# Adding the skip term D x of a Mamba-2 layer on PE, in the accumulation of y, instead of on POOL

**Profiler page.** How to read it: one execution, slowest core, us unless ns; L and a number is a source line. 1 busy time by engine, 2 the same in 40 slices (tenths; PEclk the granted TensorE clock), 3 DMA queues, 4 the chain that set the end, 5 groups by cost and what they waited for, 6 DMA issues and landing times. The chain is left out here.

```text
span 1328.5 us, 26200 instructions
## 1 busy us (share of the span) xinstructions
PE 1056.9 (80%) x6432; PEld 930.3 (70%) x6433; DVE 909.1 (68%) x2829; ACT 632.8 (48%) x1555; POOL 500.7 (38%) x519
## 2 busy tenths in 40 slices
PE   0599899699999699899799998019999999999200
PEld 0578788578788578788678787019888888899100
DVE  5767777667777667776667755637777777777386
ACT  2345555445454445554454544335555555555122
POOL 1033445233544233544234443433433334444243
PEclk9799999799999799999899999559999999999655
DMA  5001111001111001111000111663333333333593
GB/s 162 1 17 38 50 38 62 30 18 49 41 34 62 30 18 49 41 37 59 29 25 30 45 38 38 200 176 114 111 113 113 113 113 113 113 113 98 232 398 152
DMA packets 57182, 109.99 MB, mean 83 GB/s; under 512 B 10139, under 2 KB 38939, under 8 KB 55835
## 3 DMA queue, kind: packets, MB, share of 16 engines
q1 hardware_dynamic: 42739, 68.20, 16.6%
q0 software_dynamic: 13184, 36.32, 7.5%
q10 hardware_dynamic: 1152, 4.19, 0.8%
HBM read 61.68 MB, written 47.01 MB: 82 GB/s over the span
## 5 line engine op out<-in xcount | busy, mean ns | idle before, releaser
L1229 POOL DMA_INDIRECT y_rows<-yo,y_row x144 | 138.2, 959 | 212.1 <-ACT yo L1345 207.9
L1250 PE MATMUL bank<-we,xT 128*128 x864 | 178.9, 342 | 6.6 <-issue 3.2
L482 POOL DMA_INDIRECT x_rows<-x,sloti x128 | 144.3, 1127 | 93.0 <-DVE sloti L974 57.8
L1250 PEld LDWEIGHTS bank<-we,xT 128*128 128x128 f32 x864 | 137.0, 189 | 21.7 <-issue 11.3
L1250 PE MATMUL bank<-we,hTe 88*128 x864 | 137.9, 295 | 3.5 <-ACT hTe L1331 3.5
L757 ACT COPY hT<-bank 88x256 f32<-88x256 f32 x128 | 47.1, 368 | 179.1 <-PE bank L565 179.1
L573 PE MATMUL bank<-sdn,hT 88*128 88x256 f32 x512 | 132.3, 385 | 0.0
L1250 PEld LDWEIGHTS bank<-we,hTe 88*128 88x128 f32 x864 | 112.0, 189 | 5.5 <-issue 5.3
L510 PE MATMUL bank<-sup,x1T 128*128 128x352 f32 x512 | 114.1, 346 | 0.0
L885 DVE SCALAR_TENSOR_TENSOR xc<-raw,cw,xc 128x512 f32<-128x512 f32 x144 | 108.4, 753 | 5.1
L1443 DVE TENSOR_TENSOR hbe<-gse,bank 128x176 f32<-128x176 f32 x144 | 48.7, 338 | 83.9 <-ACT gse L1336 82.3
(11 more groups left out here) (220 smaller groups left out, 2622.7 us busy)
## 6 DMA issues: line engine op xcount, KB each, us to landing
xr<-x_rows SPq DMA_DIRECT2D x144, 133.0 KB, 2.1
ys<-y_rows SPq DMA_DIRECT2D x8, 2048.0 KB, 9.9
raw_e<-in_up SPq DMA_DIRECT2D x16, 352.0 KB
uTb<-in_uT SPq DMA_DIRECT2D x8, 512.0 KB, 4.0
ut<-in_u SPq DMA_DIRECT2D x32, 128.0 KB, 2.1
base<-acc SPq DMA_DIRECT2D x32, 128.0 KB, 1.7
xb<-base SPq DMA_DIRECT2D x8, 512.0 KB, 11.4
out_dram<-res_c ACTq DMA_DIRECT2D x8, 512.0 KB, 5.3
```

The costliest lines, as they stand in the source:

```text
L482: pool.indirect_dma_start(kept.x_rows, bass.IndirectOffsetOnAxis(ap=sloti[:, (c - 1) % 2, j:j + 1].bitcast(U32), axis=0), x1[:, (c - 1) % ...
L1229: pool.indirect_dma_start(kept.y_rows, bass.IndirectOffsetOnAxis(ap=y_row[:, r:r + 1].bitcast(U32), axis=0), yo[:, k % 2], None).then_inc( ...
L1250: return pe.matmul(out, x[:, a, j * P:(j + 1) * P], we[0:rows, b, bass.ds(at_col + j * width, width)], **flags)
```

**Starting point.**

| | us |
|---|---|
| median of 3 runs | 1335.54 |
| lowest, highest | 1334.04, 1343.65 |
| profiled execution: its own time | 1330.62 |
| its span | 1328.5 |
| PE busy in the span | 1056.9 (80%) |
| PEld busy | 930.3 (70%) |
| DVE busy | 909.1 (68%) |
| ACT busy | 632.8 (48%) |
| POOL busy | 500.7 (38%) |

**Task.**

```python
zxbcdt = jnp.einsum('bld,ed->ble', u, W_in)            # z, x, B, C, dt
xBC = _silu(conv(xBC) + conv_b)                        # causal, 4 taps, by channel
# state = dA * state + x * dt * B ;  y = C . state
y = ys.transpose(1, 0, 2, 3) + xh * D[None, None, :, None]   # the skip term, D by head
yg = y.reshape(batch, seqlen, D_SSM) * _silu(z)
yn = yg * lax.rsqrt(jnp.mean(yg * yg, axis=-1, keepdims=True) + EPS) * norm_w
out = jnp.einsum('bld,ed->ble', yn, W_out)
```

**Modification.**

`dskip` holds four diagonal matrices of 128 x 128, one for each block of 128 channels, with D of the channel's head on the diagonal; DVE makes them once at the start. In each chunk PE multiplies `xc` by them, which gives D x in token order, as the first term of an accumulation in `PY`; the products of `M` and `xdt` are added to it. POOL's two operations go, and `y2` and `xD` with them. DVE adds `PY` and `y1`, and in chunk 0 it multiplies `PY` by silu(z) without an addition.

```diff
--- before.py
+++ after.py
@@ -208,10 +208,9 @@
         E = sb("E", [P, NH, P])
         M = sb("M", [P, NH, P])
         xs = sb("xs", [P, DI])
-        xD = sb("xD", [P, DI])
+        dskip = sb("dskip", [P, KI, P])
         zs = sb("zs", [P, DI])
         y1 = sb("y1", [P, DI])
-        y2 = sb("y2", [P, DI])
         yg = sb("yg", [P, DI])
         ysq = sb("ysq", [P, DI])
         ygT = sb("ygT", [P, DI])
@@ -291,7 +290,6 @@
         y_made = sem("y_made")
         st_made = sem("st_made")
         state_ready = sem("state_ready")
-        y2_ready = sem("y2_ready")
         yg_ready = sem("yg_ready")
         ss_ready = sem("ss_ready")
         rms_ready = sem("rms_ready")
@@ -334,9 +332,9 @@
         CONSTS = 11
         CSG = CH * NH // 2
         DVE_BASE = 2 + 17 + NG * (TAPS - 1)
-        DVE_TURN = 17 + 2 * NG * (TAPS - 1) + CH * (11 + 3) + CH + CH - 1
+        DVE_TURN = 17 + 2 * NG * (TAPS - 1) + CH * (11 + 3) + CH - 1 + CH - 1
         POOL_BASE = 5
-        POOL_TURN = CH + CH - 1
+        POOL_TURN = CH
 
         def at(c, w=P):
             return slice(c * w, c * w + w)
@@ -464,16 +462,6 @@
                             pool.wait_ge(st_made, met(b * CH + c))
                             pool.tensor_tensor(heads(xs[:]), heads(xtok[:, c % 2]), over(din[:, at(c, NH)]),
                                                ALU.mult).then_inc(xs_ready, 1)
-                            if c:
-                                own.done(pool.tensor_tensor(heads(xD[:]), heads(xtok[:, c % 2]), over(dsk[:]), ALU.mult))
-                            else:
-                                pool.wait_ge(yg_ready, met(b * CH))
-                                pool.tensor_tensor(heads(y2[:]), heads(xtok[:, c % 2]), over(dsk[:]),
-                                                   ALU.mult).then_inc(y2_ready, 1)
-                        if 0 < c < CH:
-                            pool.wait_ge(y1_ready, met(b * (CH - 1) + c))
-                            pool.wait_ge(yg_ready, met(b * CH + c))
-                            pool.tensor_tensor(y2[:], y1[:], xD[:], ALU.add).then_inc(y2_ready, 1)
                         if c:
 
                             pool.wait_ge(slot_ready, met(b * CH + c))
@@ -498,7 +486,7 @@
             def _(pe):
                 pe.wait_ge(consts, CONSTS)
                 pe.wait_ge(loaded, 16 * LOADS)
-                pe.wait_ge(setup, 5)
+                pe.wait_ge(setup, 6)
                 pe.wait_ge(wlo_ready, len(parted))
                 pe.wait_ge(sel_ready, 4)
 
@@ -643,10 +631,12 @@
                             if c:
                                 rank(c - 1)
                             for h in range(NH):
+                                if h % 2 == 0:
+                                    pe.matmul(PY[:, at(h // 2)], xc[:, k, h // 2, at(q)], dskip[:, h // 2], start=True, stop=False)
                                 if h % 4 == 0:
                                     pe.wait_ge(M_ready, met(2 * n + 1 + h // 4))
                                 mm = pe.matmul(PY[:, at(h, HD)], M[:, h], xdt[:, at(h, HD)],
-                                               start=True, stop=True)
+                                               start=False, stop=h % 2 == 1)
                             mm.then_inc(y_made, 1)
                             pe.wait_ge(xs_ready, met(n + 1))
                             pe.wait_ge(btok_ready, met(n + 1))
@@ -862,6 +852,10 @@
                 for j in range(KI):
                     w = dve.tensor_scalar(wout[:, j], wout[:, j], nw[:, j:j + 1], None, ALU.mult)
                 w.then_inc(setup, 1)
+                for j in range(KI):
+                    w = dve.tensor_tensor(dskip[:, j].rearrange("p (h d) -> p h d", d=HD), ident[:].rearrange("p (h d) -> p h d", d=HD),
+                                          bc(dsk[:, 2 * j:2 * j + 2], 2, [P, 2, HD]), ALU.mult)
+                w.then_inc(setup, 1)
                 dve.tensor_scalar(kept.reg0[:], kept.iota_e[:], float(REGION), None, ALU.mult)
                 dve.tensor_scalar(place[:], kept.iota_e[:], float(REGION), None, ALU.mult).then_inc(setup, 1)
 
@@ -869,7 +863,7 @@
                 for j in range(2):
                     w = dve.tensor_scalar(x1[:, j, YROW:ODD], tok_p[:], float(TOPK), float((j - 2) * P * TOPK), ALU.mult, ALU.add)
                 w.then_inc(setup, 1)
-                dve.wait_ge(setup, 5)
+                dve.wait_ge(setup, 6)
 
                 def conv(own, b, k, g):
                     dve.wait_ge(raw_in, met((b * 2 + k) * NG + g + 1))
@@ -1023,12 +1017,13 @@
                             hidden(c - 1, 1)
                         if c < CH:
                             dve.wait_ge(y_made, met(n + 1))
-                            dve.wait_ge(y2_ready, met(n + 1))
-                            own.done(dve.tensor_tensor(y1[:], PY[:], y2[:], ALU.add))
+                            if c:
+                                dve.wait_ge(y1_ready, met(b * (CH - 1) + c))
+                                own.done(dve.tensor_tensor(y1[:], PY[:], y1[:], ALU.add))
                             dve.wait_ge(zs_ready, met(n + 1))
                             dve.wait_ge(ygT_made, met(n))
                             dve.wait_ge(ss_ready, met(n))
-                            dve.tensor_tensor(yg[:], y1[:], zs[:], ALU.mult).then_inc(yg_ready, 1)
+                            dve.tensor_tensor(yg[:], y1[:] if c else PY[:], zs[:], ALU.mult).then_inc(yg_ready, 1)
                             if c:
                                 dve.wait_ge(state_ready, met(n))
                                 own.done(dve.tensor_tensor(heads(state[:]), heads(state[:]), over(dec[:, 2, at(c, NH)]), ALU.mult))
```

**Estimate beforehand.** PE was taken to set the pace in the Mamba stage, but not in every chunk. Four turns, 11 us, and about 1 us at the start summed to +12 us: 1347 us predicted, range 1335 to 1361.

**Outcome.** The edit hardly moved the run time (+0.37%).

| | before | after |
|---|---|---|
| median, us (13 runs each) | 1336.1 | 1341.57 |
| lowest to highest | 1330.42 to 1343.65 | 1337.1 to 1345.25 |
| ratio of after to before | | 1.0037 (95% interval 1.0019 to 1.0055) |
| span of the profiled execution | 1328.5 | 1343.5 |
| PE, DVE, POOL busy, us | 1056.9, 909.1, 500.7 | 1091.1, 890.3, 421.5 |

The change makes the kernel slower by some 5 us (2.5 to 7.3): little, but clear of no change. PE is busy for 34 us more and POOL for 79 us less.

A forecast was written before the change was run, and what follows sets the result against it.

The forecast's parts named there:

- 1 us at the start: Program start: the four diagonals made on DVE delay PE's first product by about 1 us.
- the price of a turn: Chunks 0 to 7: 0.5 - 1.05 + 0.5 + 2.85 = 2.8 us; four turns, 11 us.
- POOL's addition is a link of the chain: Each chunk: DVE waits 0.96 us for it before y, state, convolution and the hidden tile PE needs.
- y would start when PE's products end: Chunks 1 to 3: y starts near 485.8 us instead of 486.19, making each about 0.35 us shorter.
- The 1.2 us price: Chunk 0: PE's longer products at the slow rate, nearly repaid by the dropped 0.69 us addition, about +0.5.
- the rest stays as it was: Outside the priced terms: PE's waits for x shift with DVE's chain and give little; no clock loss priced.
- the strongest way to the other side: All turns: POOL, free 2 us earlier per chunk, brings scale and x forward, taking PE's waits for x and hb; about 1330 us.

**Why the prediction was right in its mechanism and too high in its sum.**

The change costs 5 to 7 us (1341.57 for 1336.1 us, and 1341.27 for 1336.19 in a second comparison); the forecast was 12: four turns of 2.8 us and 1 us at the start. A turn is one sequence, chunks 0 to 7. The step that failed is the price of a turn: at full clock the traces give 6.5 us for the four turns together, where 11 was put.

**The main cause.** PE's four new products cost 0.9 us in each of 32 chunks, 29 us of PE's time, and it is mainly chunks 5 to 7 of each turn that pay for them. In the first three turns PE is never idle there: chunk 5 went from 20.11 to 21.00 us. With the old path put back in these chunks alone the kernel took 1330.82 us, 10.5 less than with the change throughout and 5 less than before. In chunks 1 to 3 PE was idle for 1.75 us, waiting for a tile of the shared expert that DVE makes after y, the state and a part of the convolution; the products fit into that wait, and the chain to the tile got shorter, because y follows PE's last product and no longer POOL's addition. These chunks went from 23.39 to 22.97 and from 20.65 to 20.27 us.

**That POOL's addition is a link of the chain: right.** With the skip term left out altogether the kernel took 1316.73 us against 1332.56, and y started 1.06 us earlier; with POOL's operations kept beside PE's products it took 1348.64, and chunk 1 stayed at 23.40. POOL was only 38% busy before: what its removal was worth is read from the wait ahead of DVE's addition (0.96 us), not from POOL's 71 us of busy time.

**That y would start when PE's products end: right.** The estimate was a chain shorter by 0.35 us; it was 0.40. With each product made twice y came 0.89 us later again and chunks 1 to 7 grew by as much (1369.21 us). After the change there is no slack left ahead of y.

**That a turn would cost 2.8 us: too high.** The largest part is chunk 0, put at 0.5 us. In the last turn, at full clock, it gave nothing: 13.91 became 13.86. Its 0.69 us addition is gone from DVE, and the products alone added 0.7 (with POOL's path and the addition kept it took 14.61, and without either 13.19). The 1.2 us price came from products at half clock in one trace. In the other three turns half clock falls into chunk 0, and it scatters from 15.70 to 17.95 us before and from 16.52 to 17.89 after, so that no cost can be read there.

Chunk 4 gave 0.25 instead of 0.5 in three turns (22.18 to 22.41), as the wait for the tile took up more, and 0.9 in the last turn. Chunks 5 to 7 gave 0.89 each where 0.95 was put, but for one, in which the forecast saw no wait of PE and there is one: in chunk 6 of the last turn PE waited 1.63 us for x, the layer's normed output, and after the change 0.54.

```profile
779.48 0.44 PE L557 MATMUL bank<-ident,x 128*128 128x128 f32 x2 [1.63 <-DVE x L1066]
```

```profile
789.29 0.44 PE L545 MATMUL bank<-ident,x 128*128 128x128 f32 x2 [0.54 <-DVE x L1061]
```

This chunk took 20.55 us before, at full clock, and 20.35 after. The sum is - 1.2 + 0.25 + 2.7 = 1.75 us in each of the first three turns and - 1.2 + 0.9 + 1.8 - 0.2 = 1.3 in the last, 6.5 in all. With 0.8 us for the diagonals on DVE at the start, near the 1 us put, that is 7.3 us.

**That the rest stays as it was: not quite, for the clock.** The kernel before lost time to PE's clock after the wait that the change shortens. The timeline of such a chunk before, and the windows of a stretch on either side:

```profile
292.09 0.42 PE L565 MATMUL bank<-ident,hb 128*88 128x128 f32 x2 [1.75 <-DVE hb L980]
292.35 3.12 PE L673 MATMUL bank<-wout,ygT 128*128 128x256 f32 x8
```

```profile
290.00:292.80 2.80, 1.05 (x7) 0.66 (x6) 2.69 (x7) 0.35 (x2) 1.53 (x2) 1.00 0.27 99
292.80:296.30 3.50, 3.50 (x11) 2.69 (x10) 2.87 (x5) 1.10 (x5) 1.75 (x2) 0.51 0.00 0
296.30:299.00 2.70, 2.70 (x14) 2.25 (x13) 1.08 (x5) 2.67 (x6) 0.55 (x1) 1.00 0.01 3
```

PE idles for 1.75 us, works on for some 0.7 us at full clock and then for 3.5 us at a granted clock of 0.51, which is the 1.2 GHz level, and is back at 2.4 GHz after it: eight instructions took 3.12 us that take 1.89 at full clock. In each of two traces of the kernel before, chunks 1 and 3 of one turn had this, two turns of eight in all; none of the 24 turns (72 such chunks) in six traces of the other kernels had it, where the wait is 0.85 us or less. A long chunk 3 shortens chunk 4 by 1.0 us (22.16 to 21.17), in which PE's wait for x vanishes, so the loss is 2 x 1.68 - 1.0 = 2.4 us in an execution. Chunk 6 of the last turn bears this out: after its wait of 1.62 to 1.64 us the clock fell in two of three traces (22.12 us for 20.55), one of the kernel before and the one with the old path kept in chunks 5 to 7; after a wait of 0.23 to 0.54 us it fell in none of five.

The forecast put this loss at nothing. What its end is worth in the medians stays open: the chunks' terms give 7.3 us without it and some 3 to 5 with it, and the measured 5 to 7 (intervals 2.5 to 7.3 and 3.9 to 9.6) does not decide. Sums made the same way, without the clock, give -16, 15 and 35 us against before for the skip term left out, for both paths together and for the products made twice, which measured -16, 16 and 37; with the old path kept in chunks 5 to 7 they give -2, and it measured -5. That the shorter wait is what keeps the clock up is inferred from the counts; the wait alone was not varied at fixed work.

The Trainium skill, page "TensorE: Matmul & The Clock Gate", Part 1, says that the array runs at 1.2 GHz when PE has been idle, and that the point at which it switches to 2.4 GHz differs from run to run. The traces agree on the level (0.51); that the place differs they show for the fall of the clock: the same chunks of the same kernel were slow in turn 1 in one execution and in turn 2 in another.

**That POOL's earlier finish could bring the norm's scale forward, the strongest way to the other side: in one chunk only.** POOL starts its scatters at once after the slots, but then waits longer for ACT's sum of squares: 114.1 us in all where it was 50.5. PE's waits for x add up to what they were, 6.7 us in 7 waits before and 6.9 us in 8 after. The one that shrank is that of the last turn's chunk 6, by 1.1 us: the norm's scale came 0.4 us sooner after the sum of squares, and DVE's operation that makes x took 0.41 us instead of 1.12, as it no longer ran beside a POOL product.

```profile
POOL msq L490 <- ACT ysq L814: 50.5, 20, 7.5
```

```profile
POOL msq L478 <- ACT ysq L804: 114.1, 32, 9.4
```

**What to carry to other kernels.**

Price work that moves to the busiest engine chunk by chunk: where that engine waits it is free up to the wait, where it never waits it costs all of itself, and a change may be worth keeping in some chunks only. Price work taken from an idle engine by the wait that ends on it, as a link of somebody's chain, not by its busy time. Where chunks of one kind differ in length, look at the granted clock in them: if half clock follows a wait of PE there, filling that wait may take the loss away too.

**What the runs showed of the hardware.**

A DVE operation with two SBUF inputs ran slower beside POOL's product. The two operations of chunk 1 that make `M` (128x512 each, from `E` and `gm`), before (POOL's `xD` product runs at 477.70 to 478.74) and after:

```profile
477.79 2.10 DVE L998 SCALAR_TENSOR_TENSOR M<-E,gm 128x512 f32<-128x512 f32 x2
```

```profile
486.44 1.37 DVE L992 SCALAR_TENSOR_TENSOR M<-E,gm 128x512 f32<-128x512 f32 x2
488.49 0.18 DVE L941 COPY lg<-bank 128x17 f32<-128x17 f32 x1 [0.68 <-PE bank L500]
```

0.73 us was given back, of no use here, since DVE then waits for PE (0.68 us ahead of the router's copy). With POOL's operations kept beside PE's products the two took 2.10 us again, and with the skip term left out 1.37. The Trainium skill, page "GPSIMD Engine Reference", Key points, says that POOL shares its SBUF interfaces with VectorE and contends with DVE instructions that have two SBUF inputs; these rows agree, by 2.10 against 1.37 us.

An operation with one large input ran slower beside a POOL product as well. DVE's `x` (128x256, from `res`) took 0.41 to 0.42 us in 31 of 32 chunks before, and 1.12 in chunk 6 of the last turn, where it began 0.07 us after POOL's product for `xs`; in a second trace of the same kernel it was 1.12 us at the same place.

A pause of PE of 1.75 us was followed by half clock in 4 of 24 chunks, and the price of one such stretch was 1.68 us, nearly as long as the pause; one of 1.62 to 1.64 us was followed by it in two of three traces, at a price of 1.6.
